# Layer 0 of a graph network sums normalised rows and projects the sums; the last layer streams through 32 slots

**Profile.** The page is one execution under the profiler, slowest core; times in us unless marked ns, Lnnn a source line. Parts: engine busy times, 40 slices in busy tenths (PEclk is TensorE's granted clock), DMA queues, the critical chain, the costliest instruction groups (busy, mean ns, idle before and its releaser), DMA issues.

```text
span 1257.0 us, 26494 instructions
## 1 busy us (share of the span) xinstructions
PE 1238.0 (98%) x10979; PEld 1232.6 (98%) x10979; DVE 752.1 (60%) x1348; ACT 349.7 (28%) x872; POOL 9.0 (1%) x21
## 2 busy tenths in 40 slices
PE   7999999999999999999999999999999999999997
PEld 7999999999999999999999999999999999999997
DVE  5446464578786868687979797878787840000001
ACT  3322222334643444421333235443222130000000
POOL 2000000000000000000000000000000000000000
PEclk9999999999999999999999999999999999999999
DMA  8788886820000000000000000000000068989894
GB/s 286 252 265 291 270 286 213 280 90 2 18 2 18 0 17 0 17 15 5 1 17 0 17 1 18 2 1 2 1 0 1 1 237 304 312 293 312 294 310 146
DMA packets 47245, 144.40 MB, mean 115 GB/s; under 512 B 4784, under 2 KB 13248, under 8 KB 47168
## 3 DMA queue, kind: packets, MB, share of 16 engines
q1 hardware_dynamic: 42976, 139.08, 32.4%
q10 hardware_dynamic: 3696, 3.67, 0.8%
q0 software_dynamic: 496, 0.55, 0.2%
HBM read 139.09 MB, written 4.19 MB: 114 GB/s over the span
## 4 chain that ended last, share of the span: by engine, by line
PE 92%; DVE 4%; DMA 2%; ACT 1%; issue 1%; SPq 0%; DVEq 0%; ACTq 0%
PE acc L344 86%; PE mix L378 2%; DVE ring L1010 2%; PE turn L359 2%; PE mix L395 1%; DMA X<-in_x 1%; PE turn L355 1%; DMA ring<-in_adj_t 1%; ACT V L536 0%; DVE stats L851 0%; DVE stats L855 0%; ACT U L536 0%; DVE U L1122 0%; DVE V L1249 0%; DVE mask L1154 0%
## 5 line engine op out<-in xcount | busy, mean ns | idle before, releaser
L344 PE MATMUL acc<-G,ring 128*128 128x129 f32 x6656 | 758.6, 275 | 2.6 <-DVE ring L1010 1.8
L344 PEld LDWEIGHTS acc<-G,ring 128*128 128x128 f32 x6656 | 750.4, 192 | 6.2 <-DVE ring L1010 3.9
L1010 DVE SCALAR_TENSOR_TENSOR ring<-ring,score,mask 128x1024 f32<-128x1024 f32 x384 | 483.7, 1281 | 136.9 <-PE acc L344 130.6
L344 PE MATMUL acc<-G,mask 128*128 128x129 f32 x3584 | 403.7, 275 | 1.3 <-ACT G L612 1.3
L344 PEld LDWEIGHTS acc<-G,mask 128*128 128x128 f32 x3584 | 402.4, 192 | 1.6 <-issue 1.5
L712 ACT COPY U<-acc 128x387 f32<-128x387 f32 (+1 forms) x60 | 25.5, 459 | 270.9 <-PE acc L344 269.6
L1048 DVE TENSOR_SCALAR mask<-mask 128x1024 f32 (+1 forms) x96 | 64.5, 690 | 59.2 <-DMA mask<-in_adj_t 58.4
L1224 DVE TENSOR_SCALAR zero<-U 128x8 f32<-128x8 f32 x3 | 0.5, 172 | 153.5 <-ACT U L712 153.5
L548 ACT ACTIVATE dev<-var 128x8 f32<-128x8 f32 x28 | 5.9, 211 | 251.1 <-DVE var L864 251.1
L677 ACT COPY ring<-turn 128x512 f32<-128x512 f32 x14 | 8.2, 586 | 121.5 <-DVE ring L1010 114.1
L1048 DVE TENSOR_SCALAR mask<-ring 128x1024 uint8<-128x1024 f32 x32 | 21.9, 692 | 32.8 <-DMA ring<-in_adj_t 23.1
(11 more groups left out here) (141 smaller groups left out, 484.7 us busy)
## 6 DMA issues: line engine op xcount, KB each, us to landing
mask<-in_adj SPq DMA_DIRECT2D x128, 512.0 KB, 4.7
mask<-in_adj_t SPq DMA_DIRECT2D x96, 512.0 KB, 4.7
ring<-in_adj_t SPq DMA_DIRECT2D x32, 512.0 KB, 4.6
inputs<-V ACTq DMA_DIRECT2D x4, 512.0 KB, 2.7
V<-inputs SPq DMA_DIRECT2D x4, 512.0 KB, 3.9
X<-in_x SPq DMA_DIRECT2D x3, 512.0 KB, 11.5
out_x<-V ACTq DMA_DIRECT2D x3, 512.0 KB, 8.3
X<-in_x SPq DMA_DIRECT2D x2, 256.0 KB, 3.5
```

The source lines that it names most:

```text
L344: mm = pe.matmul(acc[:, b, (s % 3) * DW:(s % 3) * DW + DW], lhs[:, s * P:(s + 1) * P], g, start=(k == 0 and s % 3 == 0), stop=(k == T - 1) ...
L1010: dve.scalar_tensor_tensor(E[k % EB], R, rank[h][:, k:k + 1], span(mask, (q * T + k) * QC, QC), ALU.max, ALU.mult).then_inc(e_made, 1)
```

**Timings so far.**

| | us |
|---|---|
| median of 3 runs | 1260.32 (1257.6 to 1260.64) |
| the profiled execution | 1258.81 |
| its span in the profile | 1257.0 |
| PE busy in the span | 1238.0 (98%) |
| DVE busy | 752.1 (60%) |
| ACT busy | 349.7 (28%) |
| PE acc (L344) on the chain that ended last | 86% |

**Computes.**

```python
h = maximum(layernorm(x), 0)
# layer 0
A = a * adj;  A[i, i] += 1 - a
x = x + relu((A / A.sum(axis=1)) @ h @ W.T + b)      # a row sum of 0 gives 0
# layer 1: two attention heads over the mask adj > 0 (with self loops)
# layer 2: one attention head over the mask adj > 0
h = maximum(layernorm(x), 0)
# layer 3
x = x + (adj.T @ h) / adj.sum(axis=0)[:, None]       # a column sum of 0 gives 0
```

**Modification.** Layer 0 now keeps the normalised rows themselves in G and sums them. Behind each quarter, the sums (with the share of the own row added) are turned, projected by W on PE, and divided and given the bias in one operation per block on DVE. The hooks of PE and DVE in layer 0 and in the first quarter of head 1 are placed anew. The last layer has 32 slots instead of 8, so each tile has a slot of its own; its last quarter is unrolled and goes through the 32 tiles twice, first for the blocks of banks 0 and 1, then for the two blocks of bank 2. The guards against a division by zero take three operations where they took five. The core of the diff:

```diff
-    DEEP = 8
+    FIRST = 8
+    DEEP = 32
+    LATE = 2
...
             def layer3(q):
-                stream(adj, lambda s: stream3[:, s, :], deep_loaded, deep_used, 4, q)
+
+                for k in range(T):
+                    if not fixed(q):
+                        if k == T - 1:
+                            sp.wait_ge(acc_summed[NB - 1], q + 4 * Q)
+                        else:
+                            sp.wait_ge(deep_used, (q - 1) * (T - 1) + k + 1)
+                    sp.dma_start(stream3[:, k, :], span(adj[k * P:(k + 1) * P, :], q * QC, QC)).then_inc(deep_loaded[k], 16)
...
+            def summed(q):
+
+                def turned():
+                    pe.wait_ge(own_made, q + 1)
+                    for s in range(S):
+                        mm = pe.transpose(turn[:, s * P:(s + 1) * P], U3[:, s, 0:D], ident[:, :])
+                    mm.then_inc(f_turned, 1)
+
+                def project():
+                    pe.wait_ge(f_wide, 2 * q + 1)
+                    wait(pe, f_placed, 2 * q)
+                    for s in range(S):
+                        mm = pe.matmul(mixed[:, s * P:(s + 1) * P], U[:, s * P:(s + 1) * P], w0T,
+                                       start=True, stop=True, skip_group_check=True)
+                    mm.then_inc(f_projected, 1)
+                return turned, project
...
                         if fixed(q) and q == 0 and k % S == 0:
-                            pe.wait_ge(f_placed, k // S + 1)
+                            pe.wait_ge(f_norm, k // S + 1)
+                        if fixed(q) and q == 0 and k == S // 2:
+                            pe.wait_ge(rest_normal, 1)
...
-            own = [feed(p, w0T, D, 0, 0) for p in range(Q)]
-            own[0][0]()
-            own[0][1]()
...
-            run(0, 0, {2: own[1][0], 4: own[1][1], 10: own[2][0], 13: own[2][1], 18: own[3][0], 21: own[3][1],
-                       28: scores_behind_projections})
+            run(0, 0, {28: scores_behind_projections})
 
             def stage0(q, more={}):
-                turned, project = feed(Q + q - 1, proj1, PW, 0, q)
-                run(0, q, {19: turned, 22: project} | more)
+                sum_turned, sum_project = summed(q - 1)
+                turned, project = feed(Q + q - 1, 2 * q - 1, proj1, PW, 0, q)
+                run(0, q, {3: sum_turned, 5: sum_project, 19: turned, 22: project} | more)
...
-                    own = feed(2 * Q - 1, proj1, PW, 1, Q)
-                    hooks = {17: own[0], 18: own[1], 19: lambda: spread_top(late_top[1]), 21: lambda: spread_rows(1),
+                    sum_turned, sum_project = summed(Q - 1)
+                    own = feed(2 * Q - 1, 2 * Q - 1, proj1, PW, 1, Q)
+                    hooks = {3: sum_turned, 5: sum_project,
+                             18: own[0], 19: own[1], 20: lambda: spread_top(late_top[1]), 22: lambda: spread_rows(1),
                              25: lambda: spread_top(late_top[2]), 26: turned, 28: lambda: spread_rows(m, 2 * Q + 1), 29: project}
...
             run(4, 0, {})
-            quarters(pe, 1, Q - 1, lambda q: run(4, q, {}))
+            quarters(pe, 1, Q - 2, lambda q: run(4, q, {}))
+            for some in (range(3 * LATE), range(3 * LATE, S)):
+                for k in range(T):
+                    pe.wait_ge(deep_loaded[k], Q * 16)
+                    products(5 * Q - 1, k, stream3[:, k, :], G[:, 0, k, :], deep_used, 0, some)
...
             def post0(q):
-                act.wait_ge(f_turned, q + Q)
-                settle()
-                act.activation(V[:, :, :], blocks(G[:, 0, :, :], q)[:, :, 0:D], ACT.Copy, scale=restc).then_inc(own_made, 1)
-                take(q)
-                divide(q)
+                take(q, alphac)
+                ready(ACT.Sqrt)
+                widen(f_turned, 2 * q + 1, f_wide)
...
             def post0(q):
+                def own_part():
+                    dve.wait_ge(acc_taken, (q + 1) * NB)
+                    st.then(dve.tensor_scalar(inv[:, :], Ud, restc, None, ALU.add))
+                    dve.scalar_tensor_tensor(Uf, blocks(G[:, 0, :, :], q)[:, :, 0:D], restc, Uf, ALU.mult, ALU.add)\
+                        .then_inc(own_made, 1)
+
                 def divisors():
...
+                    st.then(dve.scalar_tensor_tensor(zero[:, :], inv[:, :], 0.0, inv[:, :], ALU.is_equal, ALU.add))
+                    st.then(dve.reciprocal(zero[:, :], zero[:, :]))
+                    st.mark(dve.scalar_tensor_tensor(inv[:, :], inv[:, :], 0.0, zero[:, :], ALU.not_equal, ALU.mult))
+
+                def bias():
+                    dve.wait_ge(f_projected, 2 * q + 1)
                     st.wait()
...
+                    for s in range(S):
+                        ins = dve.scalar_tensor_tensor(V[:, s, :], mixed3[:, s, :], inv[:, s:s + 1], bias0_b,
+                                                       ALU.mult, ALU.add)
+                    ins.then_inc(f_placed, 1)
...
-                return [divisors, own_part, bias, add, self_loops]
+                return [own_part, divisors, bias, add, self_loops]
 
             def stage0(q, more={}):
                 post, fed = post0(q - 1), feed(1, q - 1 + Q, q - 1)
-                masks(q, at([2, 3, 5, 6, 18, 7, 8, 10, 12, 13, 15], post + fed) | more)
+                masks(q, at([1, 2, 6, 7, 18, 8, 9, 10, 12, 13, 15], post + fed) | more)
...
             other, last = top_of(2), post0(Q - 1)
-            run(1, 0, at([1, 2, 4, 6, 7, 9, 10, 13, 14, 16, 21, 23, 24, 25, 28, 31],
+            run(1, 0, at([1, 2, 9, 10, 11, 12, 13, 15, 16, 18, 23, 25, 26, 27, 28, 31],
                          last[:-1] + feed(1, 2 * Q - 1, Q - 1) + late_steps(1) + other + last[-1:]))
```

More of the change, by code:

```diff
@@ L170, in graph_layers @@
         deep_loaded = [sem(f"deep_loaded{i}") for i in range(DEEP)]
-        first_loaded = [sem(f"first_loaded{i}") for i in range(DEEP)]
+        first_loaded = [sem(f"first_loaded{i}") for i in range(FIRST)]
         consts_made, ident_zero, dve_step = sem("consts_made"), sem("ident_zero"), sem("dve_step")
@@ L219, in tile0 @@
         def tile0(q, k):
-            return ring[:, k % STREAM, :] if last_of(q) else stream0[:, k % DEEP, :]
+            return ring[:, k % STREAM, :] if last_of(q) else stream0[:, k % FIRST, :]
         def loaded0(q, k):
@@ L224, in loaded0 @@
                 return slot_loaded[k % STREAM], (k // STREAM + 1) * 16
-            return first_loaded[k % DEEP], (q * (T // DEEP) + k // DEEP + 1) * 16
+            return first_loaded[k % FIRST], (q * (T // FIRST) + k // FIRST + 1) * 16
         def quarters(eng, first, last, body, steps=None, per_turn=0):
@@ L245, in load_x @@
                 sp.dma_start(X[:, t:t + n, :], x[t * P:(t + n) * P, :].rearrange("(s p) d -> p s d", p=P)).then_inc(loaded, 16)
[L247 to L258, removed]
             def layer0(q, some=range(T)):
-                L = STREAM if last_of(q) else DEEP
+                L = STREAM if last_of(q) else FIRST
                 for k in some:
@@ L335, in _, with products @@
         def _(pe):
-            def products(n, k, lhs, g, done, fix):
-                for s in range(S):
+            def products(n, k, lhs, g, done, fix, some=range(S)):
+                for s in some:
                     b = s // 3
@@ L360, in turn_v, with feed @@
                 return mm
-            def feed(p, weights, wide, spreads, posts):
+            def summed(q):
[12 more added lines that the diff above has]
+                return turned, project
+            def feed(p, at, weights, wide, spreads, posts):
                 def turned():
                     pe.wait_ge(f_norm, p + 1)
-                    if fixed(p) and p == 0:
-                        pe.wait_ge(rest_normal, 1)
                     wait(pe, rows_kept, spreads)
@@ L371, in project @@
                 def project():
-                    pe.wait_ge(f_wide, p + 1)
+                    pe.wait_ge(f_wide, at + 1)
                     if fixed(p) and p == 2 * Q:
                         pe.wait_ge(bias_made, late_top[2])
-                    wait(pe, f_placed, p)
+                    wait(pe, f_placed, at)
                     wait(pe, post_done, posts)
@@ L443, in _ @@
                 pe.transpose(one, ident[:, :], ident[:, :])
-            pe.wait_ge(w0_loaded, 16)
-            own = [feed(p, w0T, D, 0, 0) for p in range(Q)]
-            own[0][0]()
-            own[0][1]()
             def scores_behind_projections():
                 pe.wait_ge(weights_loaded, 16 * WEIGHTS)
-                pe.wait_ge(f_placed, Q)
                 for h, raw in enumerate(ff0raw + [w2raw]):
@@ L455, in scores_behind_projections @@
                 mm.then_inc(qv_summed, 1)
-            run(0, 0, {2: own[1][0], 4: own[1][1], 10: own[2][0], 13: own[2][1], 18: own[3][0], 21: own[3][1],
-                       28: scores_behind_projections})
+            run(0, 0, {28: scores_behind_projections})
             def stage0(q, more={}):
```

(68 more changed lines are left out.)

**Outcome.** Change in run time: +0.69%.

The changed kernel takes 1267.35 us (median of 4 runs, 1266.26 to 1269.47), the kernel before 1259.57 us in the same comparison. The ratio is 1.0069, with a 95% interval from 1.0052 to 1.0086: slower by 0.7%, or about 8 us. The profiled execution has a span of 1264.4 us, 7.4 us more than before.

What follows compares the result with a forecast made beforehand. PE, busy for 98% of the span, was taken as the bound, so only its idle stretches move the time. 1260.3 - 1 - 3 + 9 was given as 1266, lowered to 1265 for possibly milder DVE crowding; range 1258.5 to 1269.5.

Steps and rivals of the forecast that it cites:

- The main cause: Head 1's first quarter: PE's tile 24 waits for the scaled sums, about 7 us against 1.8, so 5 us of PE wait.
- the top: Head 1's first quarter: the top moves two tiles back on DVE, one on PE, so PE waits 1.5 us for E 23.
- The crowding of DVE: Head 1's first quarter: the bias, held until tile 9, crowds DVE up to tile 18, some 2.5 us more.
- The end: After PE's last product: one bank remains, about 1.8 us instead of 4.8, which takes 3 us off.
- the 32 slots: Last layer: they give nothing else, since PE does not wait for the stream there.
- The start: First products could begin at about 11 us instead of 15.63, but the stream limits next; about 1 us off.
- PE's clock: Whole kernel: PE keeps the same turns, projections and products, so the time moves only by PE's idle stretches.

**Why the prediction was right, and where it was off.**

The change was forecast to cost about 5 us (1265, from 1258.5 to 1269.5); it cost about 8 (1267.35). E is a tile of the attention matrix that DVE makes for PE: PE's tile 24 reads E 24.

**The main cause, forecast and shown.** In the first quarter of head 1, PE's tile 24 needs the sums scaled by DVE. The change moved that step from behind E 24 to behind E 26, with the scaling of G behind E 25, and left PE one tile instead of two between the spread of the rows, for which E 24 waits, and its tile 24. The forecast put 5 us on this wait and 1.5 us on the top, which moved two tiles back on DVE but only one on PE. The trace after shows 4.79 and 1.45 us. With the finding of the top and the two scalings alone put back to E 22, 23 and 24 (from 23, 25 and 26) the kernel took 1261.53 us, 5.7 us less by the ratios, and the two waits shrank to 1.27 and 0. This order, not the moved projection, is most of the loss. PE's one tile instead of two was not run apart; the 1.27 us that remained fit it.

**The crowding of DVE, forecast and shown in part.** The bias, held until tile 9, leaves DVE idle early (4.1 us of waits for PE up to the turn, against none before) and late afterwards. The forecast put 2.5 us on it and named 1265 rather than its full sum because it might be milder. It was not: PE's waits from tile 13 to the turn of the normalised rows are 3.26 us, against 0.5 for E before, so 2.7 more. Starting the bias behind E 7 as well took 1.2 us off by the medians (1260.29 us, with overlapping intervals) and 1.6 us off that stretch of PE's trace. The rest stayed, so this order explains only part of the term. With it DVE waited 2.29 us for PE's projection, so an earlier bias would need an earlier projection as well, which no run tried.

**The end, right.** Three us were to come off, since one bank instead of three is divided after the last product. The stretch from the last product to the end fell from 7.0 to 3.9 us, and the last layer's part alone made the kernel before faster by 2.4 us (1.3 to 3.6). That the 32 slots give nothing more was right as well: PE's time from head 1 to the last product was the same within 0.3 us.

**The start, right in kind, mis-sized.** The step was: the first products begin sooner, but the stream is the next limit and the moved turns and projections land where PE has no idle time, so 1 us comes off. Of the four turns and projections (2.66 us each) only the first stood ahead of the first product before; the other three already stood between products. By the profiled pair half a us came off. Across executions it is nothing that can be told: with the layer 0 of before, the mark behind that layer's tile 28 lies at 260.80 and 259.49, with that of after at 257.67, 258.81 and 256.97, so 2.3 us earlier in the mean, with 2.7 us of moved work still ahead. The stream was the limit: with 1 MB of x queued behind the tiles, PE stopped waiting at 18.64 instead of 24.24, and the mark came at 255.29.

**The step that failed: PE's clock.** The forecast let only PE's idle stretches move the time and took each wait at its own length. After the 4.79 us wait, PE also ran slower, and its busy time rose from 1238.0 to 1239.8 us for the same 10979 instructions. The windows view of the changed kernel (columns: stretch in us, its length and then each engine's busy time with the count of instructions; the granted clock is the figure behind POOL):

```profile
318.00:320.00 2.00, 1.99 (x18) 1.80 (x16) 0.65 (x1) 1.76 (x6) 0.00 (x0) 1.00 0.01 4
320.00:324.70 4.70, 0.00 (x0) 0.00 (x0) 4.70 (x6) 4.67 (x13) 0.00 (x0) 0.96 0.00 0
324.70:328.00 3.30, 3.22 (x16) 3.25 (x17) 0.74 (x2) 3.30 (x6) 0.00 (x0) 0.54 0.02 5
328.00:331.00 3.00, 3.00 (x30) 3.00 (x29) 2.34 (x3) 1.17 (x2) 0.00 (x0) 1.00 0.00 0
```

The granted clock is 1.00 (2.4 GHz) up to the wait and 0.54 behind it, so near the lower level of 1.2 GHz; 16 products ran in those 3.3 us, and 30 in the next 3.0. Two tiles took 5.25 us instead of 3.74, so 1.5 us came on top. With the three steps put back the wait was 1.27 us, the granted clock stayed at 1.00, and two tiles took 3.95. The Trainium skill ("TensorE: Matmul & The Clock Gate", section "HAM oscillation — how this bites in real kernels") describes this for a PE that waits for its operands and then starts its next products throttled; the trace agrees, with 0.54. The kernel before had the same at its start, where it stopped for 2.39 us until 23.6 and then ran at 0.55:

```profile
23.60:27.00 3.40, 3.38 (x17) 3.38 (x18) 1.30 (x3) 1.07 (x2) 0.00 (x0) 0.55 0.98 365
```

The turn behind that stop took 1.70 us, where others take 1.04, and the next two tiles 4.82 instead of 3.74. So the price of such a stop, 1.7 us, could have been read from its trace. At the start the price is the same in both kernels: in the changed one the first two tiles, behind a wait of 4.18 us, took 5.48 us.

The forecast's terms, 1 and 3 us off and 9 on, add up to 5.0 us and to 1265.3; the 1266 that it gives as their sum is a slip. The change cost 7.8. Of the 2.8 us between, 1.5 is the clock, about 0.6 is what the start won less than forecast in the profiled pair, and some 0.5 us between the marks has no named cause; the other terms were each right within 0.3 us.

**What to carry to other kernels.**

When one engine sets the time and its steps are tied to numbered steps of another engine, a list of hook numbers is a schedule: count, for each hook that an engine waits for, how many pieces of work stand ahead of it on the other engine and how many the waiting engine still has to cover it. Three steps that stood one or two tiles later cost 5.7 us here, more than the 2.4 us that the last layer's part won. Moving work out of an idle stretch of the busiest engine wins only if the stretch closes; look for what fills it next (here the stream), and price a long stop with the slow products behind it.

**What the runs showed of the hardware.**

- With 32 slots the stream of the last layer ran at 409 GB/s in the stretch from 1030 to 1120 us, where with 8 slots it ran at 312 GB/s, and at 304 from 1080 to 1192 us, at PE's pace. It ran ahead and then idled (1 GB/s from 1215 to 1230 us, against 298 before), and PE's time from head 1 to the last product did not change (924.3 us in both). The Trainium skill ("DMA: Bandwidth & Descriptors", section "Where 436 GB/s comes from") names about 358 GB/s as the limit of the HBM's side per core and 435 of the ports; with one core running, 409 lies between them, and the measurement decides.
- Behind waits of 4.79 and 2.39 us PE's granted clock was 0.54 and 0.55; behind one of 1.71 us (tile 4 at the start of the changed kernel) and one of 1.27 us it was 1.00. The length of the last wait alone does not tell: with the last layer's part alone on the kernel before, eight turns behind a wait of 2.44 us ran at 1.00, and the projection behind the next wait, of 1.16 us, at 0.59. With the tiles of layer 0 loaded ahead of the last two quarters of x, the same 4.79 us wait was followed by a granted clock of 0.50 over 4.4 us, and two tiles took 6.11 us instead of 5.25: the price of the same wait differed by 0.9 us between two executions.
